# Later loads of x and a later doubling of k in an attention kernel

### Which function is being tuned?

```python
v = jnp.einsum('oc,bcn->bno', Wv, xf)
q = jnp.einsum('ic,bcn->bni', Wq, xf)
k = jnp.einsum('ic,bcn->bin', Wk, xf)
relation = jnp.einsum('bni,bim->bnm', q, k) / dist
relation = jax.nn.softmax(relation, axis=-1)
y = jnp.einsum('bnm,bmo->bno', relation, v)
u = jnp.einsum('oc,bchw->bohw', Wu, y)
mean = jnp.mean(u, axis=(0, 2, 3), keepdims=True)
var = jnp.var(u, axis=(0, 2, 3), keepdims=True)
x = jax.nn.relu((u - mean) * rsqrt(var + BN_EPS) * gamma + beta + x)
# second layer: group norm, attention over the 256 channels, projection, residual
```

### What was edited?

The doubling of k of image b goes from step 8(b-1)+3 to 8(b-1)+4. The two loads of x of image b, from the fourth image (b = 3) on, go from steps 8(b-2)+1 and +2 to 8(b-2)+5 and +6. The token loads stay in steps 8(b-1)+1 and +3. What is loaded, moved and computed stays the same. Counted within eight steps, the order was: 1 x and tokens, 2 x, 3 k and tokens; it is now: 1 tokens, 3 tokens, 4 k, 5 x, 6 x.

```diff
--- before.py
+++ after.py
@@ -76,9 +76,9 @@
 QK = {(b, h): NT * (b - 1) + h for b in range(2, B) for h in range(2)}
 QK_TAKEN = {(1, 0): 2, (1, 1): 2} | {key: step + 1 for key, step in QK.items()}
 QK_LO_TAKEN = {(1, 0): 3, (1, 1): 4} | {key: step + 2 for key, step in QK.items()}
-K_DOUBLED = {b: NT * (b - 1) + 3 for b in range(2, B)}
-
-X_LOAD = {(b, h): (4, 5)[h] if b == 2 else NT * (b - 2) + 1 + h for b in range(2, B) for h in range(2)}
+K_DOUBLED = {b: NT * (b - 1) + 4 for b in range(2, B)}
+
+X_LOAD = {(b, h): (4, 5)[h] if b == 2 else NT * (b - 2) + 5 + h for b in range(2, B) for h in range(2)}
 V_SHIFT = {(b, p): NT * (b - 1) + (5 if b == 1 else 3) + p
            for b in range(1, B) for p in range(NT // 2)}
 V_SPLIT = {(0, 0): 1, (0, 1): 1, (0, 2): 1, (0, 3): 2}
```

### Where does the old version spend its time?

One profiled execution on the slowest core, in us unless ns is written; L12 is line 12 of the kernel. 1 busy time (PEld: TensorE's weight loads), 2 busy tenths in 40 slices (PEclk: granted clock), 3 DMA queues, 4 the chain that ended last, 5 costly groups with the idle time before them and its releaser, 6 DMA issues.

```text
span 403.5 us, 7114 instructions; the slowest of 8 cores (400.7 to 403.5 us)
## 1 busy us (share of the span) xinstructions
PE 390.9 (97%) x2564; PEld 349.1 (87%) x2564; DVE 312.1 (77%) x607; ACT 244.1 (60%) x392; POOL 242.0 (60%) x141
## 2 busy tenths in 40 slices
PE   8788999989999999999999999999999999999996
PEld 7567889878997998899889979999999987888996
DVE  1579998689977988697979879888875368687863
ACT  2584784577677657666775766576754225335651
POOL 0363797798788769785977987799547010012430
PEclk9899999999999999999999999999999999999999
DMA  7928769747865895597478655956557000034542
GB/s 181 302 88 201 227 130 271 187 109 226 223 175 125 255 236 118 117 286 200 108 217 226 155 121 150 236 120 137 129 114 196 2 2 2 1 69 94 123 107 78
DMA packets 48978, 60.96 MB, mean 151 GB/s; under 512 B 5424, under 2 KB 43824, under 8 KB 48560
## 3 DMA queue, kind: packets, MB, share of 16 engines
q1 hardware_dynamic: 48368, 59.99, 58.1%
q10 hardware_dynamic: 576, 0.52, 0.4%
HBM read 19.60 MB, written 1.05 MB: 51 GB/s over the span
## 4 chain that ended last, share of the span: by engine, by line
PE 72%; DVE 15%; DMA 5%; ACT 3%; issue 3%; SPq 1%; POOL 0%; DVEq 0%; ACTq 0%
PE a_ps L410 41%; PE s_ps L410 16%; PE m_ps L410 14%; DVE turned L1010 5%; DVE pexp L983 3%; DMA tok<-x_tok_dram 3%; DMA pt<-turned 2%; DVE neg_max L1264 1%; PE s_ps L563 1%; DVE z_sum L1043 1%; ACT pexp L813 1%; SPq L310 1%; ACT pexp L891 1%; DVE kt L949 1%; DVE z L1032 1%
## 5 line engine op out<-in xcount | busy, mean ns | idle before, releaser
L1329 POOL TENSOR_TENSOR pt_lo<-pt,pt_hi 128x1024 fp32r<-128x1024 f32 (+2 forms) x48 | 109.9, 2289 | 83.4 <-ACT pt_hi L762 83.3
L410 PE MATMUL a_ps<-v,pt_hi 128*128 128x256 f32 x752 | 137.4, 283 | 1.3 <-DVE pt_lo L1024 0.8
L410 PEld LDWEIGHTS a_ps<-v,pt_hi 128*128 128x128 f32 x752 | 119.0, 191 | 5.7 <-DVE pt_lo L1024 1.6
L813 ACT ACTIVATE pexp<-pexp,neg_max 128x1024 f32<-128x1024 f32 x64 | 73.7, 1152 | 57.1 <-DVE neg_max L988 56.0
L410 PE MATMUL a_ps<-v,pt_lo 128*128 128x256 f32 x376 | 106.2, 282 | 0.0
L1010 DVE STREAM_TRANSPOSE turned<-pexp 128x1024 f32<-128x1024 f32 x69 | 96.4, 1397 | 4.0 <-ACT pexp L891 3.7
L983 DVE CUSTOM_DVE_ANT_0 pexp<-s_ps,fixed 128x1024 f32<-128x1024 f32 x63 | 76.7, 1217 | 8.9 <-PE s_ps L410 8.7
L410 PE MATMUL s_ps<-kt,qs 128*128 128x512 f32 x256 | 76.9, 421 | 3.5 <-DVE pt_lo L949 1.2
L410 PEld LDWEIGHTS a_ps<-v,pt_lo 128*128 128x128 f32 x376 | 71.7, 191 | 0.0
L762 ACT ACTIVATE pt_hi<-pt 128x1024 fp32r<-128x1024 f32 (+4 forms) x55 | 51.3, 945 | 28.3 <-DMA pt<-turned 28.3
L1329 POOL TENSOR_TENSOR in_lo<-pt,in_hi 128x1024 fp32r<-128x1024 f32 x21 | 50.5, 2403 | 20.5 <-ACT in_hi L762 20.5
(11 more groups left out here) (145 smaller groups left out, 482.6 us busy)
## 6 DMA issues: line engine op xcount, KB each, us to landing
pt<-turned SPq DMA_DIRECT2D x272, 128.0 KB, 2.7
tok<-x_tok_dram SPq DMA_DIRECT2D x16, 512.0 KB, 6.3
x_raw<-x_dram SPq DMA_DIRECT2D x14, 512.0 KB, 5.0
kt<-kt SPq DMA_DIRECT2D x6, 512.0 KB, 5.9
x_raw<-x_dram SPq DMA_DIRECT2D x4, 256.0 KB, 5.8
tok<-qkv_w_dram SPq DMA_DIRECT2D x1, 768.0 KB, 5.3
out_dram<-u SPq DMA_DIRECT2D x3, 256.0 KB, 2.2
fixed<-consts_dram SPq DMA_DIRECT2D x1, 576.0 KB, 12.1
```

Of the source, the lines that this page charges most:

```text
L410: return nc.tensor.matmul(o, a, b, start=start, stop=stop)
L813: nc.scalar.activation(pexp[:, n % 2, :], pexp[:, n % 2, :], ACT.Exp, bias=neg_max[:, t:t + 1], accum_out=row_sum[:, t:t + 1])\
L1329: nc.gpsimd.tensor_tensor(by_quadrants(pt_lo, layer, n, part), by_chunks(layer, n, part), by_quadrants(pt_hi, layer, n, part).bitcast(F32) ...
```

### What were the times without the change?

| | before |
|---|---|
| time, median of 3 executions | 404.31 us (403.29 to 404.76) |
| the profiled execution's own time | 405.32 us |
| its span, slowest core (core 3) | 403.5 us |
| spans of the other cores | 400.7 to 402.2 us (core 0: 401.4) |
| TensorE busy | 390.9 us, 97% |
| VectorE busy | 312.1 us, 77% |
| ScalarE, GpSimd busy | 244.1 and 242.0 us, 60% each |
| DMA traffic, queue 1 | 59.99 MB, 58.1% of 16 engines' span |
| `pt<-turned` | x272, 128.0 KB each, 2.7 us to landing |
| `tok<-x_tok_dram` | x16, 512.0 KB each, 6.3 us |
| `x_raw<-x_dram` | x14, 512.0 KB each, 5.0 us |
| `kt<-kt` | x6, 512.0 KB each, 5.9 us |

### What was predicted before the run?

TensorE was taken to bound the kernel where the change acts, with loads costing time only at the turn to the third image. Median 404.3 less about 1.0 us gave 403.3 us, range 402.3 to 404.9.

### Did it help?

About level: a run takes 0.32% less time than it did.

The kernel takes 403.08 us as the median of 15 executions, against 404.31 before. The ratio is 0.9968, with a 95% interval from 0.9953 to 0.9983: 0.32% faster, by more than the measurement is uncertain. Executions in which the cores of one die ran at a lower clock (417 us and more) are left out of every ratio, and of every median given further down.

What follows compares the result with a forecast made beforehand.

Steps and rivals of the forecast that it cites:

- TensorE bounds the stretch from 106 to 291 us: Core 3 has TensorE busy for all 185.00 us there; a DMA rearrangement cannot shorten it, only put a wait into it.
- The loss from 32 to 69 us: Core 0 loses 1.48 us there; core 3's chain is VectorE's in that stretch, and nothing was counted for it.
- The loss at the turn to the third image: From 69 to 88 us quadrants were to land before ScalarE asks, ending core 3's loss; gain at most 2.1 us.
- The loss of the slowest core is 1.57 us: From 69 to 88 us TensorE is busy 19.00 us on core 0 and 17.43 on core 3.
- A typical execution has 1.0 us to give: Median 404.31 us lies 1.0 under the profiled execution's 405.32, so about 1.0 us of the loss is left to give.
- Core 0, with 401.4 us, is undisturbed and is the floor: Whole-kernel spans: core 3 has 403.5 us, the undisturbed core 0 401.4, so the gain is at most 2.1 us.
- The doubled k, issued at about 72.6 us, may land too late: k or x landing late stalls TensorE by 2.1 us: about 405.4 us, two 407.5; slower by over 0.5% got 0.08.

### Why was the prediction right?

The cause of the gain: before, the quadrants of tile 11 came late on some cores. The two loads of x (issued at 57.8 and 62.1 us on the slowest core), the doubling of k (66.7) and the second half of the tokens (68.1) were issued ahead of them on the same queue. Late quadrants held up ScalarE's copy, and so GpSimd's low part and VectorE's Gram sum; TensorE waited for both, last for the Gram sum ahead of its projection of x. The slowest core took 6.80 us from the scores of tile 16 to those of tile 17, and takes 5.11 now. The x loads acted through the backlog: the first had landed at 63.6 us, before the quadrants were issued (69.0 to 72.0), but with the x loads alone moved away the doubling landed after 4.4 to 4.9 us, where it had taken 4.8 to 9.9. Shown by dose: with x loaded one step later than before, the second load into the step of the doubling, all eight cores lost there and the kernel became 0.38% slower, in part in the later images; with only x moved as in the change, or only k, none lost there and the ratios were 0.9965 and 0.9975.

Step by step:

- *TensorE bounds the stretch from 106 to 291 us, so the later images give nothing.* Right. Every core took 209.01 to 209.11 us from tile 17 to tile 63 before and after, and the kernel with the change made for its first image alone had spans of 400.0 to 400.7 us. This rests on one profiled execution of each kernel.
- *The loss from 32 to 69 us stays as it is.* Right: 1.48 us on the undisturbed core before, 1.48 us after on the core that had been the slowest.
- *The loss at the turn to the third image vanishes, because the quadrants land before ScalarE asks.* Right in its effect: TensorE is busy in all 19.00 us from 69 to 88 on the core that had 17.43. In detail not quite: four of eight cores still wait 0.16 to 1.15 us for tile 11. Being in time was not needed. What counts is how far ahead of the scores of tile 16 ScalarE starts to copy tile 11: 3.36 us is enough. Before, the four cores with 1.66 to 3.06 us lost 1.69 to 0.30 us, and the four with 3.68 us or more lost nothing; after, all have 4.57 us or more.
- *The loss of the slowest core is 1.57 us.* Undersized. From the scores of tile 8 to those of tile 17 that core took 44.84 us where undisturbed cores took 42.51, which makes 2.33 us. The 1.57 us are three gaps of TensorE (0.39, 0.84 and 0.34 us), and the gaps are too short. Each is counted from the end of the group before it, though undisturbed groups overlap by 0.16 us in these rows (scores from 80.69 to 81.78, the next group 0.93 us after their start). The groups behind the gaps also stand longer, the projection with 1.98 us for 1.88. The sum did not use the 1.57, so the time was not hurt. The wait was not for the Gram sum alone either: the first two gaps ended with GpSimd's low parts of tiles 10 and 11.
- *A typical execution has 1.0 us to give, so 403.3 us.* Near: 1.2 us came. In the executions of the kernel before that were run beside the experiments the slowest core had a median span of 402.4 us and the middle core 400.6; after the change 401.25 and 400.6. Only the tail moved: 31 of 168 core spans lay above 401.6 us before, 4 of 112 after.
- *Core 0, with 401.4 us, is undisturbed and is the floor.* Half right. It lost nothing at the turn, but ScalarE waited 2.73, 2.12 and 1.50 us for quadrants there too, and its copy of tile 11 stood 3.68 us ahead of those scores, 0.32 above the brink. Its span was long for another reason, a late start (tile 8 at 42.8 us), so 401.4 is no floor: after the change the same core had 400.2. That it lies close to the 401.25 us that the slowest core typically has after the change is luck, and with it part of the hit on the time.
- *The doubled k, issued at about 72.6 us, may land too late, at 78.5 to 82.5 us, or x too close to its projection.* The issue was placed within 1 us, the landing was mis-sized. On the slowest core after, the doubling was issued at 71.67 and took 4.7 us, so it was there at 76.4, 4.0 us ahead of the scores at 80.39; on the tightest core it was 2.3 us ahead. The first half of x landed 1.7 to 4.1 us ahead of its projection, so neither stalled TensorE. The 9.9 us of before belonged to the backlog that the change takes away, so it was no price for a transfer in the new place.

The rows of the doubling and of the quadrants beside it on that core, from 70 to 73 us; the last number is us to landing:

```profile
kt<-kt SPq DMA_DIRECT2D x1, 512.0 KB, 4.7
pt<-turned SPq DMA_DIRECT2D x3, 128.0 KB, 2.9
```

Before, from 66.5 to 68 us on the slowest core, the core's DMA moved 406 GB/s, and the packets of its queue took 104% of 16 engines' time; in the same stretch of the same core after it is 198 GB/s and 87%. The Trainium skill, "Perfetto Trace Analysis", section "Roofline", gives about 435 GB/s as what one core's 16 DMA engines move together; the 406 lies under that and near it. The Trainium skill, "DMA: Bandwidth & Descriptors", section "Queues, rings and completion order", says that each DMA engine takes its descriptors (the pieces of a transfer) in the order of the ring, the queue's list on that engine. That agrees with ScalarE's waits for the quadrants of tile 11: 2.63 to 4.86 us on the eight cores where k, x and tokens stand right ahead of them, and none to 1.64 us where the doubling was moved behind them.

What stays open: a loss of 0.1 to 0.5 us between the scores of tile 8 and of tile 16 on a few cores: 0.14 us on one core before, 0.14 and 0.23 on two after, 0.5 on one with only the loads of x moved, up to 0.46 on three with only the doubling of k moved. The trace names a releaser for the first alone (GpSimd's low part of an early tile), and no run isolated the cause. An execution without a profile has no marks, so whether its later images lose time is open too. Why the same queue served the cores so unequally before (the doubling landed after 4.8 us on one and 9.9 on another) was not tried either.

### What carries over to other kernels?

Where small transfers that engines wait for share a queue with large ones that have time, the order of issue is what to tune. Measure it as a margin: the distance from the start of the late transfer's consumer to the work that it would hold up. Here a core that lost nothing was 0.3 us from the brink, and as the slowest of eight cores sets the time, the gain was in the tail of the cores and not in their middle. Once the margin is above the brink, more of the same gives nothing: with only the loads of x moved the kernel took 403.1 us, with only the doubling 403.35, with both 403.08, and these do not differ beyond the noise.

### What did the runs show of the hardware?

The same program with the same data sizes had 9.9 us for the doubling of k on one core and 4.8 us on another in one execution before, where loads of x and tokens had just been issued ahead of it; after, with a load of tokens alone issued shortly ahead, all eight cores had 4.6 to 5.7 us. Behind more loads the landings were longer here, and more unlike from core to core. Issuing is not free either: behind the doubling and x in one step, the issue of the tokens took 1.89 to 2.02 us on the eight cores, where before it took 0.58 in the same step, and no quadrant behind it was issued until it was done.
